# Attention and a quantised linear layer: the values' matmuls ahead of the last exponent matmul, some passes on GpSimd, loop written out

**Profiler page.** The page is one execution under the profiler, slowest core; times in us unless marked ns, Lnnn a source line. Parts: engine busy times, 40 slices in busy tenths (PEclk is TensorE's granted clock), DMA queues, the critical chain, the costliest instruction groups (busy, mean ns, idle before and its releaser), DMA issues.

```text
span 785.3 us, 14185 instructions
## 1 busy us (share of the span) xinstructions
PE 681.1 (87%) x4431; PEld 172.2 (22%) x4431; DVE 682.5 (87%) x832; ACT 594.0 (76%) x1152; POOL 159.0 (20%) x278
## 2 busy tenths in 40 slices
PE   5589999999999989899879998989899998889751
PEld 3012212211122222222212222222221121112120
DVE  4898898899998988998969888999999989997387
ACT  3018888888888878788868888888798889888830
POOL 3400021110120322251201132331212111231213
PEclk9558999999999999999989999999999999999975
DMA  3660002232061002332051102313032100000300
GB/s 92 193 136 2 15 15 95 95 95 56 16 139 45 15 3 96 96 96 55 16 124 45 45 15 96 95 48 86 19 84 70 45 15 15 15 15 16 103 32 27
DMA packets 40360, 46.78 MB, mean 60 GB/s; under 512 B 8032, under 2 KB 22496, under 8 KB 40288
## 3 DMA queue, kind: packets, MB, share of 16 engines
q1 hardware_dynamic: 40288, 45.86, 21.6%
HBM read 22.32 MB, written 23.53 MB: 58 GB/s over the span
## 4 chain that ended last, share of the span: by engine, by line
PE 38%; DVE 34%; issue 13%; ACT 7%; DMA 4%; SPq 1%; POOL 1%; DVEq 0%; ACTq 0%; POOLq 0%
DVE neg_max L890 26%; PE psum L577 16%; PE psum L523 12%; PE psum L561 6%; ACT probs L835 5%; PE psum L594 2%; DVE stats L955 1%; PE psum L613 1%; DVE denom L928 1%; DMA denom<-head_outputs 1%; PE psum L602 1%; PE psum L631 1%; DVE shift_turned L898 1%; DMA q_stack<-shift_scratch 1%; DMA denom<-inverse_sums 1%
## 5 line engine op out<-in xcount | busy, mean ns | idle before, releaser
L890 DVE TENSOR_REDUCE neg_max<-psum 128x1 f32<-128x1024 f32 x512 | 603.4, 1215 | 63.2 <-PE psum L523 58.7
L835 ACT ACTIVATE probs<-psum 128x512 f32<-128x512 f32 x1024 | 533.3, 606 | 128.2 <-PE psum L561 127.7
L523 PE MATMUL psum<-k_stack,q_stack 51*128 51x512 bf16 x1024 | 310.8, 396 | 49.2 <-DVE neg_max L890 32.2
L561 PE MATMUL psum<-q_stack,k_stack 53*128 53x512 bf16 x1024 | 332.9, 387 | 17.6 <-ACT probs L835 10.2
L577 PE MATMUL psum<-probs,v_stage 128*32 128x512 f32 x2048 | 274.0, 608 | 0.0
L523 PEld LDWEIGHTS psum<-k_stack,q_stack 51*128 51x128 bf16 x1024 | 68.3, 94 | 363.2 <-DVE neg_max L890 326.9
L561 PEld LDWEIGHTS psum<-q_stack,k_stack 53*128 53x128 bf16 x1024 | 76.5, 93 | 119.4 <-ACT probs L835 103.2
L1240 POOL TENSOR_TENSOR shift_parts<-neg_max,zeros 128x16 bf16<-128x16 f32 x32 | 7.1, 221 | 263.6 <-DVE neg_max L890 263.6
L577 PEld LDWEIGHTS psum<-probs,v_stage 128*32 128x32 f32 x2048 | 40.6, 108 | 64.2 <-issue 53.1
L1275 POOL TENSOR_TENSOR v_stage<-v_full,bias_all 128x32 f32<-128x32 f32 x128 | 29.5, 271 | 0.1
L803 ACT ACTIVATE heads_sb<-psum 128x512 f32<-128x512 f32 x32 | 19.1, 597 | 5.0 <-PE psum L577 3.8
(11 more groups left out here) (101 smaller groups left out, 270.6 us busy)
## 6 DMA issues: line engine op xcount, KB each, us to landing
head_outputs<-heads_sb SPq DMA_DIRECT2D x32, 256.0 KB, 2.1
q_stack<-query_rows SPq DMA_DIRECT2D x32, 192.0 KB, 4.3
k_stack<-key_rows_scratch SPq DMA_DIRECT2D x32, 192.0 KB, 5.3
query_rows<-q_parts SPq DMA_DIRECT2D x18, 256.0 KB
key_rows_scratch<-k_parts SPq DMA_DIRECT2D x18, 256.0 KB
x_in<-in_x SPq DMA_DIRECT2D x4, 512.0 KB, 3.9
x_res<-in_x SPq DMA_DIRECT2D x4, 512.0 KB, 6.5
numer<-head_outputs SPq DMA_DIRECT2D x3, 512.0 KB, 4.8
```

Of the source, the lines that this page charges most:

```text
L523: mm = nc.tensor.matmul(max_slot(k)[:, kh, :], q_stack[rows, slot, head // 2, q0:q0 + 128], k_stack[rows, slot, head // 2, kh * 512:(kh + ...
L561: nc.tensor.matmul(ring(exp_turn(h, 2 * k + n)), k_stack[rows, slot, head // 2, kt * 128:(kt + 1) * 128], q_stack[rows, slot, head // 2, q ...
L835: nc.scalar.activation(probs[:, k, n, :], ring(exp_turn(h, 2 * k + n)), ACT.Exp)\
L890: nc.vector.tensor_reduce(neg_max[:, h % 2, column:column + 1], max_slot(k), op=ALU.max, axis=AX.XY, negate=True).then_inc(max_taken, 1)
```

**Old kernel.**

- time, median of 3 (lowest, highest): 793.69 us (790.9, 794.3)
- the profiled execution: its time, its span: 787.15 us, 785.3 us
- mean granted TensorE clock: 0.947
- busy TensorE / VectorE / ScalarE / GpSimd: 681.1 / 682.5 / 594.0 / 159.0 us
- the maxima (VectorE, 512 of 128x1024): 603.4 us busy, 63.2 us idle before them
- the exponents (ScalarE, 1024 of 128x512): 533.3 us busy, 128.2 us idle before them
- the values' matmuls (TensorE, 2048): 274.0 us busy
- chain that ended last: TensorE, VectorE, issue, ScalarE: 38%, 34%, 13%, 7%

**Computes.**

```python
q, k, v = x @ W.T + b                                # per head
scores = q @ k.T / sqrt(8) + alibi_bias              # bias = -slope[h] * key position
attn = softmax(scores)
x = layernorm(x + (attn @ v) @ Wo.T + bo)
xq, wq = mxfp4_pseudo_quant(x), mxfp4_pseudo_quant(weight)   # blocks of 32, power-of-two scales, clip at 6
x = layernorm(x + xq @ wq.T + bias)
```

**Modification.** TensorE: in every second step the values' group goes between the second maximum matmul and the wait of the last exponent matmul. VectorE's four bf16 casts of each batch's q and k split go to GpSimd, which now does the whole split (q in half 1, k in half 3). The clip of the first three batches goes from VectorE to GpSimd, in one pass. The normalise passes of the first three batches go from ScalarE (and for the second one of the third batch from VectorE) to GpSimd. The loop over the two middle batches is written out on all engines.

```diff
@@ tensor
                         for n in range(2):
                             if more:
                                 max_half(mb, mh, mk, n)
+                            if n == 1 and (k == 1 or k == 3):
+                                if h > 0:
+                                    weigh_values(b, h - 1, KT - 2 + k // 2)
+                                elif not first:
+                                    weigh_values(tb, HALVES - 1, KT - 2 + k // 2)
+                            if n == 1 and k >= 5 and k % 2 == 1:
+                                weigh_values(b, h, (k - 5) // 2)
                             wait_bank(b, exp_turn(h, 2 * k + n), first, last)
                             exp_half(h, k, n)
-                        if k == 1 or k == 3:
-                            if h > 0:
-                                weigh_values(b, h - 1, KT - 2 + k // 2)
-                            elif not first:
-                                weigh_values(tb, HALVES - 1, KT - 2 + k // 2)
-                        if k >= 5 and k % 2 == 1:
-                            weigh_values(b, h, (k - 5) // 2)
@@ every engine
-            with pe.Fori(1, B - 1) as b:
+            for b in range(1, B - 1):
                 batch_row(b, False, False)
@@ scalar
-                        if not first and (h == 3 or h == 7 and not last) and k in NORMALISE_AT:
-                            for t in range(2):
-                                t += 2 * NORMALISE_AT.index(k)
-                                if h == 3:
-                                    normalise(tb, 1, normed, t)
-                                else:
-                                    normalise(tb, 2, res, t)
@@ vector
-                            if (h, k) == (2, 1):
-                                q_hi(nb)
-                            if (h, k) == (2, 4):
-                                q_mid(nb)
-                            if (h, k) == (3, 9):
-                                k_hi(nb)
-                            if (h, k) == (3, 12):
-                                k_mid(nb)
...
-                            if last and (h, k) == (7, 3):
-
-                                normalise(tb, "rstd2", res, all_tiles, tail_a)
...
-                            if h == 4 and 9 <= k <= 14:
-                                n = (k - 9) % 2
-                                (clip, exponents, make_rounder)[(k - 9) // 2](
+                            if h == 4 and 11 <= k <= 14:
+                                n = (k - 11) % 2
+                                (exponents, make_rounder)[(k - 11) // 2](
                                     tb, all_tiles, (n * KT // 2, (n + 1) * KT // 2))
@@ gpsimd
+            def split_parts(nb, full, parts, copied, saved, n):
+
+                before = 2 * PARTS * (nb - 1) + n * PARTS
+                pool.wait_ge(copied, 2 * nb + 2)
+                pool.wait_ge(saved, nb * 16 * len(TERMS))
+                nc.gpsimd.tensor_copy(parts[:, 0, :], full[:, :]).then_inc(parts_g, 1)
+                pool.wait_ge(parts_g, before + 1)
+                nc.gpsimd.tensor_tensor(rest[:, :], full[:, :], parts[:, 0, :], ALU.subtract).then_inc(parts_g, 1)
+                pool.wait_ge(parts_g, before + 2)
+                nc.gpsimd.tensor_copy(parts[:, 1, :], rest[:, :]).then_inc(parts_g, 1)
+                pool.wait_ge(parts_g, before + 3)
+                nc.gpsimd.tensor_tensor(parts[:, 2, :], rest[:, :], parts[:, 1, :], ALU.subtract).then_inc(parts_g, 1)
...
+            def normalise(r, n, dst):
+
+                pool.wait_ge(tail_g, g_tail(r, f"offset{n}"))
+                for t in range(KT):
+                    ins = nc.gpsimd.tensor_scalar(dst[:, t, :], res[:, t, :], rstd[:, t:t + 1], offset[:, t:t + 1],
+                                                  ALU.mult, ALU.add)
+                ins.then_inc(tail_n, 1)
...
+            def clip(r):
+                pool.wait_ge(tail_g, g_tail(r, "z"))
+                nc.gpsimd.tensor_scalar(flat(z[:, :, :]), flat(z[:, :, :]), FP4_MAX, -FP4_MAX, ALU.min, ALU.max)\
+                    .then_inc(tail_g, 1)
...
+                    if h == 3 and not first:
+                        normalise(tb, 1, normed)
+                    if h == 7 and not first:
+                        normalise(tb, 2, res)
                     if h == 4 and not first:
                         make_z(tb)
+                        clip(tb)
                         normed1_biased(tb, (0, KT))
                     if h < HALVES - 1:
                         split_shift(b, h + 1)
...
+                    if h == 1 and not last:
+                        split_parts(nb, q_full, q_parts, q_copied, q_saved, 0)
                     if h == 3 and not last:
-                        k_rest(nb)
-                        k_lo(nb)
+                        split_parts(nb, k_full, k_parts, k_copied, k_saved, 1)
```

More of the change, by code:

```diff
@@ L23 @@
 LEAD = PAIRS + 8
+PARTS = 4
 SHIFT_AT = 2 * PAIRS - LEAD
@@ L51 @@
 V_TAIL = ["sums_inverted", "stats1", "moments1", "amax", "amax_kept", "power", "scale", "inverse", "factor",
-          "clipped", "exponents", "rounder", "stats2", "moments2"]
-G_TAIL = ["x_biased", "attended", "residual1", "var1", "rstd1", "offset1", "z", "normed1_biased", "rounded_up", "rounded",
+          "exponents", "rounder", "stats2", "moments2"]
+G_TAIL = ["x_biased", "attended", "residual1", "var1", "rstd1", "offset1", "z", "clipped", "normed1_biased", "rounded_up", "rounded",
           "quantised", "residual2", "var2", "rstd2", "offset2"]
-NORMALISE_AT = (5, 9, 11, 13)
-A_TAIL = ["normed1", "normed2"]
+N_TAIL = ["normed1", "normed2"]
 FIRST, LATE1, LATE2 = B - 1, B, B + 1
@@ L95, in g_tail, with n_tail @@
     return r * len(G_TAIL) + G_TAIL.index(step) + 1
-def a_tail(r, step):
-    return r * len(A_TAIL) + A_TAIL.index(step) + 1
+def n_tail(r, step):
+    return r * len(N_TAIL) + N_TAIL.index(step) + 1
 EXPS = 2 * PAIRS
@@ L264, in layer @@
         v_ready, v_copied = sem("v_ready"), sem("v_copied")
-        parts_v, parts_g = sem("parts_v"), sem("parts_g")
-        tail_v, tail_g, tail_a = sem("tail_v"), sem("tail_g"), sem("tail_a")
+        parts_g = sem("parts_g")
+        tail_v, tail_g, tail_n = sem("tail_v"), sem("tail_g"), sem("tail_n")
         o_copied, f_copied = sem("o_copied"), sem("f_copied")
@@ L420, in store_out @@
                 else:
-                    sp.wait_ge(tail_a, a_tail(r, "normed2"))
+                    sp.wait_ge(tail_n, n_tail(r, "normed2"))
                 a, z = tiles
@@ L480, in batch_row @@
                     if h == 3 and not last:
-                        sp.wait_ge(parts_g, 4 * b + 2)
+                        sp.wait_ge(parts_g, 2 * PARTS * b + PARTS)
                         save_parts(nb, q_rows, q_parts, q_saved)
                     if h == 4 and not last:
-                        sp.wait_ge(parts_g, 4 * b + 4)
+                        sp.wait_ge(parts_g, 2 * PARTS * b + 2 * PARTS)
                         save_parts(nb, k_rows, k_parts, k_saved)
@@ L502, in _ @@
             batch_row(0, True, False)
-            with sp.Fori(1, B - 1) as b:
+            for b in range(1, B - 1):
                 batch_row(b, False, False)
@@ L788, in copy_f @@
                     .then_inc(f_copied, 1)
[L790 to L796, removed]
             def copy_heads(b, h):
@@ L869, in _ @@
             batch_row(0, True, False)
-            with act.Fori(1, B - 1) as b:
+            for b in range(1, B - 1):
                 batch_row(b, False, False)
@@ L898, in shift_turn @@
                 nc.vector.transpose(shift_turned[:, :], shift_parts[:, :]).then_inc(shift_trn, 1)
[L900 to L916, removed]
             def invert_sums(r, tiles):
@@ L963, in row_moments, with normalise @@
                     last.then_inc(tail_v, 1)
-            def normalise(r, g_step, dst, tiles, done=tail_v):
+            def normalise(r, g_step, dst, tiles):
                 dve.wait_ge(tail_g, g_tail(r, g_step))
@@ L969, in normalise @@
                                                    ALU.subtract, ALU.mult)
-                last.then_inc(done, 1)
+                last.then_inc(tail_v, 1)
             def block_amax(r, tiles, part=None):
@@ L975, in block_amax @@
                 else:
-                    dve.wait_ge(tail_a, a_tail(r, "normed1"))
+                    dve.wait_ge(tail_n, n_tail(r, "normed1"))
                 a, z = part or tiles
@@ L1011, in clip @@
             def clip(r, tiles, part=None):
[L1012 to L1015, removed]
+                dve.wait_ge(tail_v, v_tail(r, "z"))
                 a, e = part or tiles
@@ L1022, in exponents @@
             def exponents(r, tiles, part=None):
-                dve.wait_ge(tail_v, v_tail(r, "clipped"))
+                if r >= FIRST:
+                    dve.wait_ge(tail_v, v_tail(r, "clipped"))
+                else:
+                    dve.wait_ge(tail_g, g_tail(r, "clipped"))
                 a, e = part or tiles
@@ L1147, in batch_row @@
```

(29 more changed lines are left out.)

**After the run.** Run time went down by 1.4%.

The changed kernel took 781.70 us (median of 4 runs, 778.86 to 783.03) against 793.78 us before on the same chips (median of 4, 790.9 to 794.3): ratio 0.9857, 95% interval 0.9822 to 0.9893. It is 1.4% faster, some 12 us where 33 us were forecast. The profiled execution took 782.04 us, with a span of 780.1 us. The profiled execution of before was one of its quicker ones (787.15 us), so the two traces differ by 5.2 us only; what the traces do not show of the rest comes from the timed experiments.

The account below looks back on a forecast made before the run. VectorE's maxima were taken to pace the kernel between 68 and 720 us, with 55.5 us lost waiting for score matmuls. Gains of 6 + 17 + 6 + 7 - 3 = 33 us took 793.7 to about 761 us, range 743 to 783.

Parts of the forecast that it names:

- 6 + 17 + 6 + 7 - 3: Gains in us: normalise passes 6, values' group 17, loop seam 6, casts and clips 7, less 3 for GpSimd chains; 33 in all.
- Values' group ahead of the last exponent matmul: On TensorE, the group of about 1.0 us goes before the wait for ScalarE's bank, so late ScalarE holds less; gain 17 us.
- The share of VectorE's waits that should go, 40%: Of the other 42 us of VectorE's waits outside the seam, some 40% should go, estimated at 17 us.
- Values' groups 2.71 us apart: At 304.69 and 307.40 us, against 2.38 us for two maxima; read as TensorE's last exponent matmul waiting for ScalarE's bank.
- The written-out loop: At the seam between the two loop passes TensorE issues nothing for 4.61 us; straight code should save about 6 us.
- The passes: Work moved to GpSimd: 6 us from normalise passes, 7 us from casts and clips, less 3 us for longer chains.
- The price of the normalise passes: Taking them off ScalarE: five stages of four pairs at about 0.3 us each, worth 6 us.
- the time taken off VectorE: VectorE loses 12 casts of 0.68 us, 8 us, plus 2 us of clips; most on its path, say 7 us.
- Longer GpSimd chains: GpSimd takes over passes at up to 2.37 us each; longer chains ahead of the shifts cost perhaps 3 us.
- The other side that the prediction named: Added passes delay GpSimd's shift split, VectorE waits before its transpose, TensorE's clock drops: about 800 us; slower by over 0.5% 0.07.

**Why the prediction was wrong.**

The main cause of the gain is the written-out loop, and most of it was given back by the earlier values' group. Measured apart: the loop written out alone takes the kernel from 792.5 to 777.7 us (14.8 us gained); moving the passes to GpSimd then gains 8.5 us more (769.2 us); and putting the values' group ahead costs 12.5 us (781.7 us). The forecast was 761 us, from the sum 6 + 17 + 6 + 7 - 3.

**Values' group ahead of the last exponent matmul, forecast to gain 17 us: the failed step.** The prediction said that TensorE stood at that matmul, waiting for a bank from ScalarE, with the group and the next maxima's matmuls held up behind, and that the group in front would free them. Measured, the group in front costs 12.5 us (13.9 us with the passes left where they were). The share of VectorE's waits that should go, 40%, rested on no row. Two errors are in it.

The first is a misread stretch. Values' groups 2.71 us apart, with a pair of normalise passes between them on ScalarE, were taken as TensorE held up by ScalarE. The row to look at was VectorE's, in the same microseconds of the kernel before:

```profile
303.25 0.68 DVE L912 CAST k_parts<-k_full 128x1024 bf16<-128x1024 f32 x1
303.85 1.22 DVE L890 TENSOR_REDUCE neg_max<-psum 128x1 f32<-128x1024 f32 x1
304.98 0.20 DVE L898 STREAM_TRANSPOSE shift_turned<-shift_parts 128x32 bf16<-128x32 bf16 x1
305.10 2.45 DVE L890 TENSOR_REDUCE neg_max<-psum 128x1 f32<-128x1024 f32 x2
307.47 0.68 DVE L916 CAST k_parts<-rest 128x1024 bf16<-128x1024 f32 x1
308.07 3.48 DVE L890 TENSOR_REDUCE neg_max<-psum 128x1 f32<-128x1024 f32 x3
```

None of these has an idle time in front: VectorE was busy throughout, and the period was longer because it had two casts and a transpose to do. TensorE's wait for ScalarE lay inside time that VectorE needed anyhow. It was idle time of an engine that did not set the pace, and taking it away could gain nothing there. In the last half of each middle batch (a half is an eighth of a batch, 16 steps) a late ScalarE did reach VectorE, with waits of 0.26 to 0.35 us beside each pair of normalise passes; but the group ahead left them at 0.33 to 0.35 us. ScalarE was busy there without a pause, with four exponents and a pair of passes in each 2.7 us, so it was its own work that set the pace and not the order on TensorE. A row of the kernel before shows how little there was to have:

```profile
L561 PE MATMUL psum<-q_stack,k_stack 53*128 53x512 bf16 x1024 | 332.9, 387 | 17.6 <-ACT probs L835 10.2
```

All idle time of TensorE in front of its exponent matmuls was 17.6 us, 10.2 us of it ended by ScalarE's exponents. The forecast hoped for 17 us from the group and 6 us from the normalise passes by relieving that wait.

The second is what the move sets off. The group is 1.0 us of TensorE, and in its new place it delays the last exponent of the step by that much. The exponents go through a ring of three PSUM banks. Where it skips two turns in mid-half, because no projection or tail work stands there, the next exponent matmul needs the very bank of the delayed one, and TensorE, working in order, holds back the maxima's matmul behind it: VectorE's wait there grew from 0.19 to 0.71 us, and the half from 19.52 to 20.17 us. With the group of that one step moved alone the kernel took 773.0 instead of 769.2 us, 3.8 us of the cost (2.6 us between the traces). In the last batch the later copy of the heads delayed the chain of DMAs on which GpSimd and then VectorE wait, and two halves grew by 2.8 and 1.4 us. Between the traces of the changed kernel and of that with all groups put back (780.1 and 767.4 us) six halves with the bank conflict hold 3.9 us, these two halves 4.2 us, the middle batches 2.6 us, and the rest is spread. TensorE also waits some 0.18 us for ScalarE's copy of the heads at the first group of 28 halves, 5.0 us in all, where it never waits with the groups behind; how much of that reaches VectorE is not shown. The parts do not add up group by group: with that one step's group put back and the other seven ahead the kernel did not get faster but took 784.9 us. Of the 4.4 us between those two traces (784.5 and 780.1 us) 3.0 us lie in the end of the kernel, where the clock fell earlier; why those seven cost the rest is open.

**The written-out loop, forecast at 6 us for its seam, was worth 14.8 us.** The mechanism at the seam was read rightly, and its size too: TensorE issues nothing for 4.6 us at the way back to the head of its loop, and the half around it shrank by 6.5 us. The two middle batches shrank by 3.5 us besides, which the forecast did not have, and some 5 us of the gain stand in no trace (the traced execution of the kernel before took 787.2 us, the median was 792.5 us). With the loop kept on TensorE alone the kernel took 788.8 us against 777.7 us, so 11.1 us hang on TensorE's loop. The trace shows 6.2 us of them in the seam's half and 4.5 us at the end, where the granted clock fell earlier; the end is not shown to come from the loop, since the kernel before, with the same loop, has none of it in its trace. Around the seam (388 to 412 us) the granted clock was 0.86 before and 1.00 after: behind the pause (404 to 409 us) it was 0.53, about the lower level, 1.2 GHz, and the first matmul took 0.60 us where such a matmul took 0.39 us ahead of it. The Trainium skill ("Runtime: NRT & Kernel Launch", Instruction fetch mechanics) says that a taken branch whose target lies outside the two pages held makes the engine wait for a fetch by DMA; the 4.6 us at the branch agree with that, and no run here shows the fetch itself. Why the kernel with the loop varies more (787.2 to 797.4 us, against 777.5 to 780.3 us written out) is not shown either.

**The passes, forecast at 6 + 7 - 3 = 10 us, gained 8.5 us.** The total was near because errors in its terms offset each other. Compared are the traces with the loop written out and the group in its old place, without and with the moved passes (775.7 and 767.4 us). The price of the normalise passes was right where VectorE had time to lose: the two halves that hold the second set of them in each middle batch shrank by 0.31 and 0.92 us, 1.23 us for four pairs and so 0.3 us a pair as forecast, though no cast or clip left VectorE there. In the last batch two pairs alone gave 0.31 us. The term that was mis-sized is the time taken off VectorE, 8 us of casts and 2 us of clips, forecast to give 7 us: in the first batch, which has no normalise pass and no clip, four casts of 0.68 us gave 0.98 us, and in the half of each middle batch that lost two casts and nothing else they gave 0.54 us. That is 2.1 us for eight of the twelve casts, 5.5 us of VectorE. In the other halves casts or clips left together with normalise passes, and their shares were not measured apart.

**Longer GpSimd chains, forecast to cost 3 us, cost nothing that is seen.** With the group in its old place VectorE waits 2.1 us in all for GpSimd's shifts, against 1.9 us with the passes left where they were. The 3.2 us wait in the changed kernel comes from the delayed DMAs, not from GpSimd's passes: with the group ahead and no pass moved it is 2.95 us.

The other side that the prediction named, about 800 us by delayed shifts, did not come.

**What to carry to other kernels.**

Before a wait of one engine is priced, look at the engine that sets the pace in the same microseconds: if it has no idle time there, the wait is free, and removing it gains nothing. Where an engine is full with its own work, another order on its neighbour does not shorten the period; taking work off it can. When work is put in front of a wait, follow what it delays, the next user of the same buffer above all, and look where the buffer order has a short distance. A change of several parts is measured by its parts: here the best kernel (769.2 us) is the change without one of them.

**What was not expected of the hardware.**

On GpSimd a pass with one tensor operand (128 x 1024 in float32) took 1.04 us, for the clip as for the cast, against 2.13 to 2.36 us for an operation on two tensors of that size. A normalise pass of 128 x 128 took 0.448 us there and 0.539 us on ScalarE. The Trainium skill ("GPSIMD Engine Reference", Performance versus the Vector engine) lays the higher cost of two operands to one read port shared by both; the 2.0 to 2.3 times measured here agree, and the port itself no run here shows.

The 64 KB save of the inverse sums in the last batch let the load behind it go after 1.9 us with the groups behind, and after 3.6 to 4.0 us in the three kernels that had seven or all groups ahead. In the middle batches it was 1.7 to 1.9 us in all of them. What delays it is not shown.
